# Attention and feed-forward layer on eight cores: the second layer norm emitted in four pieces per tile

**Trace summary.** The page is one execution under the profiler, slowest core; times in us unless marked ns, Lnnn a source line. Parts: engine busy times, 40 slices in busy tenths (PEclk is TensorE's granted clock), DMA queues, the critical chain, the costliest instruction groups (busy, mean ns, idle before and its releaser), DMA issues.

```text
span 4510.0 us, 61519 instructions; the slowest of 8 cores (4501.8 to 4510.0 us)
## 1 busy us (share of the span) xinstructions
PE 3369.4 (75%) x21768; PEld 2032.7 (45%) x21768; DVE 1340.5 (30%) x1970; ACT 1550.2 (34%) x2609; POOL 127.6 (3%) x217
## 2 busy tenths in 40 slices
PE   0877777777777776234778897879887987889786
PEld 0444444444444443011445565556555655556554
DVE  0344444444444444588311101110111011110111
ACT  0233333333333333688522222222222322222222
POOL 0000000000000000000000000000000000000000
PEclk9988888888888887555888898889888988899888
DMA  6122222222222220333110001000001001000100
GB/s 112 47 66 66 66 66 72 73 71 71 82 84 75 66 66 33 101 102 104 43 38 29 29 20 38 29 37 17 33 29 38 20 29 38 29 29 20 38 29 19
DMA packets 77971, 231.30 MB, mean 51 GB/s; under 512 B 7760, under 2 KB 24400, under 8 KB 77664
## 3 DMA queue, kind: packets, MB, share of 16 engines
q1 hardware_dynamic: 36368, 134.80, 9.3%
q0 software_dynamic: 41312, 92.55, 7.7%
HBM read 185.65 MB, written 67.11 MB: 56 GB/s over the span
## 4 chain that ended last, share of the span: by engine, by line
PE 65%; ACT 13%; DVE 11%; DMA 5%; issue 5%; ACTq 0%; DVEq 0%; POOLq 0%; POOL 0%; SPq 0%
PE pH L937 20%; PE pA L919 10%; PE pB L919 10%; PE pR L275 5%; PE pOA L401 4%; PE pOB L401 3%; PE pR L298 2%; DMA y<-out 2%; PE pD L275 2%; PE pD L298 2%; DVE osq L360 2%; ACT x_fm L901 2%; ACT out L833 2%; PE pR L595 1%; DVE rowsA L325 1%
## 5 line engine op out<-in xcount | busy, mean ns | idle before, releaser
L937 PE MATMUL pH<-WpjT,h 128*128 128x512 bf16 x4096 | 1100.9, 394 | 275.6 <-ACT h L926 275.6
L937 PEld LDWEIGHTS pH<-WpjT,h 128*128 128x128 bf16 x4096 | 409.7, 101 | 582.8 <-issue 327.4
L919 PE MATMUL pA<-x_fm,WfcT 128*128 128x256 bf16 x4096 | 578.6, 288 | 93.5 <-ACT x_fm L901 93.5
L919 PE MATMUL pB<-x_fm,WfcT 128*128 128x256 bf16 x4096 | 569.9, 285 | 0.0
L989 DVE TENSOR_TENSOR r<-pH,x1tm 128x512 f32<-128x512 f32 x128 | 88.6, 692 | 1559.5 <-PE pH L978 1549.2
L919 PEld LDWEIGHTS pA<-x_fm,WfcT 128*128 128x128 bf16 x4096 | 418.2, 103 | 279.1 <-issue 122.2
L919 PEld LDWEIGHTS pB<-x_fm,WfcT 128*128 128x128 bf16 x4096 | 418.6, 102 | 176.7 <-issue 15.0
L926 ACT ACTIVATE h<-pA,bfc_sb 128x256 bf16<-128x256 f32 x512 | 242.8, 474 | 691.6 <-PE pA L919 690.6
L926 ACT ACTIVATE h<-pB,bfc_sb 128x256 bf16<-128x256 f32 x512 | 242.9, 474 | 631.4 <-PE pB L919 629.1
L275 PE MATMUL pR<-x_fm,WqT 128*128 128x512 bf16 x768 | 188.2, 401 | 109.2 <-DMA x_fm<-xT 108.9
L401 PE MATMUL pOA<-WoT,o2f_sb 128*128 128x512 bf16 x512 | 175.8, 505 | 75.4 <-ACT o2f_sb L391 75.4
(11 more groups left out here) (166 smaller groups left out, 3828.9 us busy)
## 6 DMA issues: line engine op xcount, KB each, us to landing
x_tm<-x SPq DMA_DIRECT2D x16, 2048.0 KB, 9.1
x1s<-x1o POOLq DMA_DIRECT2D x64, 512.0 KB, 3.9
x1tm<-x1s SPq DMA_DIRECT2D x32, 1024.0 KB, 4.8
y<-out POOLq DMA_DIRECT2D x64, 512.0 KB, 2.9
wst_sb<-wfcT SPq DMA_DIRECT2D x32, 512.0 KB, 4.2
x_fm<-xT POOLq DMA_DIRECT2D x16, 1024.0 KB, 10.5
wst_sb<-wprojT SPq DMA_DIRECT2D x32, 512.0 KB, 3.9
wstg<-wfcT SPq DMA_DIRECT2D x32, 512.0 KB, 4.1
```

The costliest lines, as they stand in the source:

```text
L919: e.matmul(p[:, 0:T2], WfcT[:, d_ * FF + f_ * 128:d_ * FF + f_ * 128 + 128], x1_fm[:, d_ * T2:(d_ + 1) * T2], start=(d_ == 0), stop=(d_ == ...
L937: e.matmul(pH[ii * 2 + hf][:], h1_sb[bb][:, ii * 128:ii * 128 + 128], WpjT[:, f_ * D + hf * 512:f_ * D + hf * 512 + 512], start=(f_ == 0), ...
```

**Old kernel.**

| what | value |
|---|---|
| time, median of 2 runs | 4514.6 us (4513.99 to 4515.22) |
| time of the profiled execution | 4511.6 us |
| span in its trace, slowest core | 4510.0 us (cores 4501.8 to 4510.0) |
| TensorE matmul busy | 3369.4 us, 75% |
| ScalarE busy | 1550.2 us, 34% |
| VectorE busy | 1340.5 us, 30% |
| matmuls into pH (L937) | 1100.9 us busy; 275.6 us idle before them, ended by ScalarE's Gelu (L926) |
| ScalarE waiting for the store of y (before L833) | 180.1 us, 16 times |

**Computes.**

```python
# x: (8, 8192, 1024) float32
x = layernorm(x + attn(x))     # chunked linear attention, 8 heads of 128
x = layernorm(x + ffn(x))      # the part that the change touches is this layernorm
# attn: q, k, v = x Wq^T, x Wk^T, x Wv^T; causal linear attention;
#       divided by max(|q . cumsum(k)|, 1); rmsnorm per head; times Wo^T
# ffn:  h = gelu(x Wfc_q^T + b + lora), 1024 -> 4096
#       y = h Wproj_q^T + b + lora,     4096 -> 1024   (weights fake-quantised to 8 bits)
# layernorm(x) = (x - mean) / sqrt(var + 1e-5)
```

**Change tried.** The closure that emitted a whole layer norm becomes a list of four pieces: statistics, reciprocal standard deviation, and the normalisation and store of each half of the tile. One piece is emitted at each of the blocks 4, 10, 16 and 22 of every tile, odd ones included. The operations, operands and buffers are the same.

```diff
-        def emit_ln2(t, b, res_t, sqs_out):
-            t_red = P.op("vector", ... reduce_sum ...)
-            P.wait("scalar", res_t[-1])
-            P.wait("scalar", res_t[-2])
-            P.wait("scalar", fr2["out"])
...
+        def make_ln2(t, b, res_t, sqs_out):
+            st = {}
+            def p_stats():
+                st["red"] = P.op("vector", ... reduce_sum ...)
+                P.wait("scalar", res_t[-1])
+                P.wait("scalar", res_t[-2])
+                P.wait("scalar", fr2["out"])
...
+            def p_rstd():
...
+            def p_norm(i2):
+                def f():
+                    P.wait("vector", fr2["out"])
...
+                    if i2 == 1:
+                        fr2["r2n"][b] = later(*st["out_t"])
+                return f
+            return [p_stats, p_rstd, p_norm(0), p_norm(1)]
...
             for fc in range(NFC):
-                if fc == 4 and t % 2 == 0:
-                    while pending_ln2:
-                        pending_ln2.pop(0)()
+                if fc in (4, 10, 16, 22) and pending_ln2:
+                    pending_ln2.pop(0)()
...
-            pending_ln2.append(lambda tt=t, bb=b, rr=res_t, ss=sqs_out:
-                               emit_ln2(tt, bb, rr, ss))
+            pending_ln2.extend(make_ln2(t, b, res_t, sqs_out))
         while pending_ln2:
             pending_ln2.pop(0)()
```

More of the change, by code:

```diff
@@ L822, in build_program @@
         pending_ln2 = []
-        def emit_ln2(t, b, res_t, sqs_out):
-            t_red = P.op("vector", "ve", lambda e, bb=b: e.reduce_sum(
-                R1(8, 2)[:].rearrange("p (c o) -> p c o", o=1),
-                r2_sb[bb][:].rearrange("p (c d) -> p c d", d=D), axis=AXX))
-            P.wait("scalar", res_t[-1])
-            P.wait("scalar", res_t[-2])
-            P.wait("scalar", fr2["out"])
[L831 to L865, removed]
@@ new lines, in make_ln2 @@
+        def make_ln2(t, b, res_t, sqs_out):
+            st = {}
+            def p_stats():
+                st["red"] = P.op("vector", "ve", lambda e, bb=b: e.reduce_sum(
+                    R1(8, 2)[:].rearrange("p (c o) -> p c o", o=1),
+                    r2_sb[bb][:].rearrange("p (c d) -> p c d", d=D), axis=AXX))
+                P.wait("scalar", res_t[-1])
+                P.wait("scalar", res_t[-2])
+                P.wait("scalar", fr2["out"])
+                sqs = []
+                for i2 in range(2):
+                    sqs.append(P.op("scalar", "ac",
+                               lambda e, ii=i2, bb=b: e.activation(
+                                   out_sb[0][:],
+                                   r2_sb[bb][:, ii * D:(ii + 1) * D], AF.Square,
+                                   accum_out=R1(2 + ii)[:])))
+                sqs_out.extend(sqs)
+                st["sqs"] = sqs
+            def p_rstd():
+                P.wait("vector", st["red"])
+                P.op("vector", "ve", lambda e: e.tensor_scalar_mul(
+                    R1(10, 2)[:], R1(8, 2)[:], 1.0 / D))
+                P.op("vector", "ve", lambda e: e.tensor_mul(
+                    R1(12, 2)[:], R1(10, 2)[:], R1(10, 2)[:]))
+                P.wait("vector", st["sqs"][-1])
+                t_var = P.op("vector", "ve", lambda e: e.scalar_tensor_tensor(
+                    R1(14, 2)[:], R1(2, 2)[:], 1.0 / D, R1(12, 2)[:],
+                    OP.mult, OP.subtract))
+                P.wait("scalar", t_var)
+                t_sq = P.op("scalar", "ac", lambda e: e.activation(
+                    R1(4, 2)[:], R1(14, 2)[:], AF.Sqrt, bias=eps_col[:],
+                    scale=1.0))
+                P.wait("vector", t_sq)
+                P.op("vector", "ve", lambda e:
+                     e.reciprocal(R1(4, 2)[:], R1(4, 2)[:]))
+            def p_norm(i2):
+                def f():
+                    P.wait("vector", fr2["out"])
+                    P.op("vector", "ve", lambda e, ii=i2, bb=b:
+                         e.tensor_scalar_sub(
+                             out_sb[ii][:], r2_sb[bb][:, ii * D:(ii + 1) * D],
+                             R1(10 + ii)[:]))
+                    tn = P.op("vector", "ve", lambda e, ii=i2:
+                              e.tensor_scalar_mul(out_sb[ii][:], out_sb[ii][:],
+                                                  R1(4 + ii)[:]))
+                    st.setdefault("out_t", []).append(tn)
+                    P.wait("gpsimd", tn)
+                    fr2["out"] = P.op("gpsimd", "gd", lambda e, tt=t, ii=i2:
+                        e.dma_start(
+                            out=y_d[tt * T2 + ii * 128:tt * T2 + ii * 128 + 128, :],
+                            in_=out_sb[ii][:]), 16)
+                    if i2 == 1:
+                        fr2["r2n"][b] = later(*st["out_t"])
+                return f
+            return [p_stats, p_rstd, p_norm(0), p_norm(1)]
```

**Predicted.** The prediction took TensorE to bound the feed-forward pass except where ScalarE makes it wait. Gains of 290 and 16 us (306), less 40 and 10, net about 256 us: 4514.6 becomes 4258 us, range 4215 to 4315.

**After the run.** The edit saved 5.9% of the run time.

The changed kernel takes 0.9414 of the time before (95% interval 0.9401 to 0.9427). The executions that are compared lie around 4246.9 us against 4514.6 us, and the profiled one took 4247.6 us with a span of 4245.9 us. The median over all 11 executions, 4265.9 us, also holds some in which the cores of one die ran at a lower clock; the comparisons leave those out.

The account below looks back on a forecast made before the run.

Parts of the forecast that it names:

- 1.73 us the pace of two blocks: TensorE in the feed-forward pass: usual pace given as 1.73 us for two blocks, about 0.87 us each.
- The flush of two norms costs 19.3 us, 15 times, 290 us.: Feed-forward tiles: one with two layer norms lasts 83.30 us, the next 64.00; fifteen such differences of 19.3 us go, 290 us.
- ScalarE is held 11.03 us by the store, since the next Square writes into the output buffer.: Between two norms, ScalarE stands 11.03 us until the first's second store lands; Gelus queue behind and TensorE stops.
- Two short stops per tile, 0.4 and 0.9 us, 40 us in all.: Added in 31 tiles: Squares, then a Sqrt between table loads, before a Gelu stop TensorE 0.4 and 0.9 us; 40 us.
- The end is 16 us shorter.: Kernel's tail: one norm left instead of two; the first held the end from 4474.57 to 4490.41, about 16 us.
- 10 us allowed for a lower clock after the short stops.: TensorE after the added short stops: some may lower the clock briefly; 10 us allowed.
- the way to 4460 us: Rival: all 62 short stops drop TensorE's clock, about 3.4 us each, 211 us; time near 4460 us; chance within 2% 0.04.

**Why the prediction was right.**

The main cause of the gain of about 265 us is that TensorE no longer stands still behind a serial layer norm on ScalarE: its idle time before the second group of matmuls of a block, ended by a late Gelu, fell from 275.6 to 39.4 us. The forecast was 4258 us; the kernel took about 4247 us, 0.9414 of the time before. TensorE's timeline in the kernel before shows one of the long stops and the groups after it:
```profile
3036.00 1.86 PE L937 MATMUL pH<-WpjT,h 128*128 128x512 bf16 x4 [17.87 <-ACT h L926]
...
3042.26 1.03 PE L937 MATMUL pH<-WpjT,h 128*128 128x512 bf16 x4
```
The four groups that start at 3036.00 take 6.26 us to the next, against 3.5 us at the usual 0.87 us each; the granted clock of the first three is 0.50. So the lower clock costs some 2.8 us after each long stop. (The forecast calls 1.73 us the pace of two blocks; it is that of one block, with its two groups. Nothing in its sum rests on that.) Point by point:

- *The flush of two norms costs 19.3 us, 15 times, 290 us.* Right in kind, and 8 us too small. The forecast set one tile with a flush beside one without, and that one was the longest of its kind. From the starts of all tiles, those with a flush last 83.3 us and those without 63.4 us: 19.9 us per flush, 298 us in all.
- *ScalarE is held 11.03 us by the store, since the next Square writes into the output buffer.* Right as a description of the trace, and incomplete as a cause. With the Square's junk output moved to another buffer, and nothing else changed, the kernel still took 4460.5 us: ScalarE then waited 8.19 us for VectorE, which executes in order and had the first norm's two halves and the store between them ahead of the second norm's statistics. With the statistics of both norms also emitted ahead of the stores it took 4339.3 us. So taking away the store wait that the profile names was worth 53 us, and the order of VectorE's queue behind it 121 us more; what the order is worth without the moved buffer was not measured. The change removes both waits, since it never puts a second norm directly behind a first; the forecast did not need to tell them apart.
- *Two short stops per tile, 0.4 and 0.9 us, 40 us in all.* Right in kind, and 6 us too small. The idle times are 0.35 and 0.81 us, 39.4 us in all, but from the start of one group of matmuls to the next the stops cost 0.52 and 0.97 us, some 1.5 us per tile and 46 us in 31 tiles. That agrees with a changed tile of 64.86 us, 1.5 us more than a tile without a flush before. The short stops are what the four pieces bring. With one whole norm in every tile the stop is 3.68 us, the lower clock follows it, and the kernel took 4353.8 us; splitting that norm over blocks is worth the remaining 107 us. A likely reason, not tried by itself, is that the Squares and the Sqrt then each meet ScalarE's 1.26 us of idle time per Gelu and TensorE's slack separately.
- *The end is 16 us shorter.* The mechanism was right and the term a little large: 38.6 us from the last residual addition to the end became 24.7, a gain of 13.9 us. The forecast counted up to the Squares of the last norm; by then, in the kernel before, that norm's sum on VectorE (2.29 us, at 4487.21 us) had already run.
- *10 us allowed for a lower clock after the short stops.* Not needed. After stops of 0.35 and 0.81 us the next group of matmuls followed at its full pace of 0.86 us. So the way to 4460 us, in which each short stop drops the clock for about 3.4 us, did not come about; its price was high too, as even the long stops were followed by a loss of only 2.8 us.

The sum with what was measured is 298 + 13.9 - 46 = 266 us, against a difference of the two spans of 264.1 us. The forecast's 256 us are close to it in part by luck: a flush taken 8 us too small in all and 10 us set aside for a clock that did not fall stand against stops 6 us and an end 2 us too favourable. Spreading the norms evenly over the tiles was not part of the cause: with the same pieces emitted only in even tiles, two norms each, three blocks apart instead of six, the kernel took 4243.7 us.

The changed kernel loads ScalarE's function tables twice per norm, where a pair shared one load of each kind, and ScalarE is 41 us busier for it. The Trainium skill, page "ScalarE: Activation LUTs", section "Table sets: the hidden batching unit", advises to batch activations by table set. Here breaking up the batch did no harm that outweighed the shorter stops: 32 more loads of 1.28 us came with 265 us less time. What the loads cost by themselves was not measured.

**What to carry to other kernels.**

Where a producer on an in-order engine feeds TensorE, cut side work into pieces close to the producer's idle time between two feeds, and place them several feeds apart (six and three blocks did equally well here); an engine at 34% busy still stopped TensorE for 18 us at a time. When the profile names a wait, look for what stands behind it in the other engine's queue before you count its length as a gain: here 11 us of wait per flush were only some 3 us of gain until the order was changed too. A flush's price is read best by laying stretches with it beside the same stretches without it, from start to start and over several of them: one pair of windows gave 19.3 us here, all tiles 19.9 us. The idle time that a row gives for a short stop is less than the stop costs: 1.16 us against 1.5 us per tile.

**What the runs showed of the hardware that had not been expected.**

The lower clock at the start of a tile lasts for a varying time after nearly the same pause. TensorE's timeline at a tile's start in the changed kernel:
```profile
3122.54 1.87 PE L935 MATMUL pA<-x_fm,WfcT 128*128 128x256 bf16 x8 [3.00 <-ACT x_fm L917]
3124.20 1.91 PE L935 MATMUL pB<-x_fm,WfcT 128*128 128x256 bf16 x8
3126.34 1.49 PE L953 MATMUL pH<-WpjT,h 128*128 128x512 bf16 x3 [0.22 <-PE pB L935]
3127.62 1.17 PE L935 MATMUL pA<-x_fm,WfcT 128*128 128x256 bf16 x8
3128.62 1.03 PE L953 MATMUL pH<-WpjT,h 128*128 128x512 bf16 x4
```
in the kernel with the pieces in even tiles only:
```profile
3049.16 1.86 PE L935 MATMUL pA<-x_fm,WfcT 128*128 128x256 bf16 x8 [3.00 <-ACT x_fm L917]
...
3054.10 1.03 PE L953 MATMUL pH<-WpjT,h 128*128 128x512 bf16 x4
```
and in the kernel before, in a tile with a flush:
```profile
3007.67 1.86 PE L919 MATMUL pA<-x_fm,WfcT 128*128 128x256 bf16 x8 [3.09 <-ACT x_fm L901]
...
3012.75 1.03 PE L937 MATMUL pH<-WpjT,h 128*128 128x512 bf16 x4
```
The first four groups take 6.08 us in the first case, 4.94 and 5.08 us in the others, instead of 3.5 us at the usual pace. The granted clock is 0.50 for the first three groups in the changed kernel, and is back at 1.00 in the third group in the other two. (One of the four matmul records is missing in the group at 3126.34, so its own start is not read.) In the kernel before the two lengths took turns: the tile after this one, without a flush, took 6.14 us (3090.86 to 3097.00). In the changed kernel every tile from 2341 us on has the long one, 5.9 to 6.2 us. With the pieces in even tiles only it is 4.7 to 5.2 us in 19 tiles and 6.0 to 6.4 us in the other ten. The means, 6.04 and 5.44 us, differ by 0.6 us, about what the tiles of that kernel are shorter by (64.30 against 64.86 us); what sets the length was not tried.

In the changed kernel a switch of function tables cost its 1.28 us and no more: the load at 3078.97 us starts 0.08 us after the Sqrt at 3078.60 us has ended, and the Gelu at 3080.27 us starts 1.30 us after the load. The Trainium skill, page "ScalarE: Activation LUTs", section "What ACT_TABLE_LOAD costs", adds about 1.38 us of drain to each switch; this trace shows none there, and the measurement decides.
